# A memset and a wait between the gathers of a group in the message layer

## The chip, the cores and the metric

The kernel runs on one core of a Trainium2 chip. A core has five engines with an instruction stream each: TensorE (PE, with its weight loads shown apart as PEld), VectorE (DVE), ScalarE (ACT), GpSimd (POOL) and SyncE (SP). They meet only through semaphores. Work memory is SBUF with 128 partitions; PE writes to PSUM; tables that are gathered from lie in DRAM. The metric is the time of one execution on the device in microseconds (us), as the median of several runs.

## What is computed

A graph network with 6250 nodes of 96 features and 106250 edges, sorted by their target node: four graph layers, each followed by a sum with its input and a layer norm. The last of the four is the message layer, to which the change belongs. Cut to what matters:

```python
node_feat = _mlp(x, W_node, b_node, g_node, beta_node)
edge_feat = _mlp(edge_attr, W_edge, b_edge, g_edge, beta_edge)
row, col = (edge_index[0], edge_index[1])
message = jnp.concatenate([x[row], x[col], edge_feat], axis=1)
message = _mlp(message, W_msg, b_msg, g_msg, beta_msg)   # h = relu(message @ W + b), then normalized over all edges
agg = jax.ops.segment_sum(message, col, num_segments=node_feat.shape[0])
return agg + node_feat
```

## The kernel before, in words

Edges are taken in groups of 1024: 8 tiles (U = 8) of 128 edges, NG = 104 groups. In the first layers 24 groups are gathered in each of four rounds; GpSimd's `gather` (L822) already sets eight values per partition, the tile `pause`, and waits for that between gathers (L820, L821). The middle layers gather without it (L1437).

In the message layer the product with W_msg is split. The part of the source node, x @ Wsrc, is computed once for all nodes and stored to the DRAM tensor `table`; the part of the target node is stored to `qtable`. For each group g:

- GpSimd issues eight indirect DMAs (L1971), one for each tile: 128 rows of 96 values from `table` into the row buffer `rows[g % 4]`. There are NROW = 4 such buffers. Ahead of the eight it waits until DVE has added the rows of group g - 4 (semaphore q["hs"], L1968), and raises `loop_gate`.
- SP loads the window of `qtable`, 80 rows, when PE has finished the products of an earlier group (L1985, L1986).
- PE, in `step`: `preact` (L2144, L2146) multiplies edge features and the window for the next group; `operands` transposes edge features and one-hot matrices (L2125, L2126, L2130) and multiplies the edge features (L2135) for the group after the next; `sums` (L2158, L2160) adds up the messages of this group by target node. `operands` needs ScalarE's copy L2003 before L2135.
- DVE, in `step`: `add_rows` (L2081) adds the gathered rows to the products; it waits for the products, for ScalarE, and for the eight gathers (semaphore `gathered`). Behind it in DVE's order come `hots` (L2068), `accumulate_sums` (L625, L2089) and the copy of the transposes (L2075).
- ScalarE takes relu and squares of the sum (L2013, L2015) and copies (L2003, L2008, L2020).

The loop over k around this runs once with these inputs, but its bounds are in a register, so the values that are waited for are worked out from k by a register instruction. In the middle of the first layers, rare stray edges are handled in a loop of their own (L827 to L834, and L1420 to L1427): GpSimd copies eight indices (L830, L1423), waits for its copy by a register's value, raises `loop_gate` (L832, L1425), and gathers.

Of the kernel before, what the change touches and what calls it, by code (L numbers as in the profile page):

```python
# [5 lines left out]
def build(nc, x, pairs, weight_rows, edges, tails, mats_dram, rows_dram, bias_rows, cols, w_edge, out, N, E, F, FE):  # L6
# [4 lines left out]
    P, U = 128, 8  # L11
    GE = P * U
    NG = -(-E // GE)
# [34 lines left out]
    NGATH = NG - GFIRST  # L48
# [13 lines left out]
    with ctx:  # L62
        def sb(name, shape, dt=fp32):
            return ctx.enter_context(nc.sbuf_tensor(name, shape, dt))
# [4 lines left out]
        def sem(name):  # L69
            return ctx.enter_context(nc.semaphore(name))  # L70
# [60 lines left out]
        pause = sb("pause", [P, U])  # L131
# [131 lines left out]
        loop_gate = sem("loop_gate")  # L263
# [335 lines left out]
        def passes(eng):  # L599
            return eng.value_load(kcnt[0:1, 0:1], min_val=1, max_val=MAXW)  # L600
# [35 lines left out]
        got, paused = [sem(f"got{i}") for i in range(3)], sem("paused")  # L636
# [11 lines left out]
        ROUNDS = 5  # L648
# [6 lines left out]
        spots[0:2] = [3.5, 4.5]  # L655
        order = sorted([(i + 1.0, 0, i) for i in range(NBLK)] + [(spots[k], 1, k) for k in range(NGATH)])
        UNITS = [(kind == 0, i) for _, kind, i in order]
        SPOT = [[p for p, (is_block, i) in enumerate(UNITS) if is_block == want] for want in (False, True)]

# [1302 lines left out]
        with nc.Block() as block:  # L1962
            @block.gpsimd
            def _(eng):
                K = passes(eng)
                with eng.Fori(0, K) as k:
                    for g in range(NG):
                        eng.wait_ge(q["hs"], k * NG + max(g - 1, 2))  # L1968
                        eng.sem_inc(loop_gate, 1)
                        for u in range(U):  # L1970
                            eng.indirect_dma_start(  # L1971
                                out=rows[g % NROW][:, u, :], out_offset=None, in_=table[:, :],
                                in_offset=bass.IndirectOffsetOnAxis(ap=idx_all[:, g, u:u + 1], axis=0)).then_inc(gathered[g % NROW], 16)
# [366 lines left out]
```

## Time and profile before

| | us |
|---|---|
| median of three runs | 4417.65 |
| lowest and highest | 4399.41, 4431.79 |
| profiled execution: time | 4390.51 |
| profiled execution: span of the trace | 4388.7 |
| TensorE busy in the span | 3545.9 |
| GpSimd busy in the span | 2383.0 |

The profile is one execution on the chip. Rows of the timeline give start, duration, engine, line, operation, output and inputs, and in square brackets for how long the engine sat idle before and what released it; "issue" is time in which the engine waited for nothing that the profile shows, "remote" a wait that could not be put down to one instruction. Register, semaphore and branch instructions don't count as busy and are not in these rows. The end of a matmul is modelled. A gather's row ends when GpSimd has issued it, not when its data have landed. The granted clock is given as a share of 2.4 GHz.

### The profile page before, as it was taken

The numbers are of one execution on the slowest core, as the hardware profiler recorded it, in microseconds if no ns is written. First come the engines' busy times: TensorE is split into PE (matmuls) and PEld (weight loads), VectorE is DVE, ScalarE is ACT, GpSimd is POOL, SyncE is SP. The second block draws the span as 40 slices with busy tenths as digits, with TensorE's granted clock in tenths as the row PEclk, the third lists the DMA queues.
The fourth block names the chain that finished last, engine by engine and source line by source line (L and its number), as shares of the span: only waits on it lengthen the run. The fifth ranks groups of instructions, "written<-read, shape, count | busy, mean of one in ns | idle before, by whom it ended". The sixth has DMA issues, their size and how long they took to land. (4 is left out here: it accounts for less than half of the span.)

```text
span 4388.7 us, 67171 instructions
## 1 busy us (share of the span) xinstructions
PE 3545.9 (81%) x24721; PEld 3029.6 (69%) x24721; DVE 1756.2 (40%) x5367; ACT 1271.3 (29%) x2184; POOL 2383.0 (54%) x3034
## 2 busy tenths in 40 slices
PE   2688987995998698578788678489898998988987
PEld 1466675773776476466666566389888998988987
DVE  6789951333223232355445445622222222222223
ACT  4455540001000000145445445322222222222223
POOL 3645547656575766356666663255555555555550
PEclk8799997997998799689888788655555555555555
DMA  3444455764576466211111111211111111111110
GB/s 124 157 153 172 166 183 185 249 239 152 202 252 222 161 232 230 74 31 39 33 39 36 35 37 62 69 31 32 32 32 32 33 32 32 33 33 32 32 32 23
DMA packets 163590, 436.03 MB, mean 99 GB/s; under 512 B 63497, under 2 KB 105650, under 8 KB 142918
## 3 DMA queue, kind: packets, MB, share of 16 engines
q1 hardware_dynamic: 91528, 303.37, 19.0%
q0 software_dynamic: 71744, 128.42, 11.3%
q8 instruction: 199, 3.26, 0.3%
q14 instruction: 119, 0.97, 0.1%
HBM read 338.11 MB, written 93.49 MB: 98 GB/s over the span
## 5 line engine op out<-in xcount | busy, mean ns | idle before, releaser
L1971 POOL DMA_INDIRECT arena<-table,idx_all x832 | 789.7, 949 | 793.9 <-DVE arena L2081 423.0
L1310 PE MATMUL ps<-arena 128*128 128x288 bf16 x7644 | 1154.5, 297 | 56.4 <-issue 30.4
L1310 PEld LDWEIGHTS ps<-arena 128*128 128x128 bf16 x7644 | 774.9, 102 | 290.6 <-issue 59.9
L822 POOL DMA_INDIRECT work_all<-parts_dram,idx_all x768 | 802.2, 1044 | 233.1 <-issue 115.0
L1437 POOL DMA_INDIRECT arena<-table,idx_all x512 | 525.5, 1026 | 350.3 <-issue 145.0
L2144 PE MATMUL ps<-M,arena 96*128 96x96 f32 x1664 | 556.1, 437 | 18.0 <-issue 16.8
L2144 PEld LDWEIGHTS ps<-M,arena 96*128 96x128 f32 x1664 | 424.5, 312 | 18.4 <-issue 17.0
L2075 DVE COPY arena<-ps 80x1024 bf16<-80x1024 bf16 x104 | 71.4, 687 | 798.3 <-PE ps L2130 554.0
L2146 PE MATMUL ps<-arena 80*128 80x96 bf16 x2496 | 357.0, 274 | 0.0
L1188 PE MATMUL ps<-arena,spare 128*128 128x245 bf16 x975 | 297.6, 312 | 69.4 <-ACT arena L878 31.6
L2146 PEld LDWEIGHTS ps<-arena 80*128 80x128 bf16 x2496 | 342.9, 159 | 6.8
L1675 PE MATMUL ps<-work_all,gathot 128*128 128x245 f32 x1000 | 272.6, 415 | 67.7 <-DVE gathot L1520 36.4
L2003 ACT ACTIVATE arena<-ps 96x256 bf16<-96x256 bf16 x104 | 39.5, 380 | 928.3 <-PE ps L2126 649.3
L878 ACT ACTIVATE arena<-ps 128x980 bf16<-128x980 f32 x234 | 230.9, 990 | 233.5 <-PE ps L1188 210.3
L1681 PE MATMUL ps<-arena,X 128*96 128x250 f32 x980 | 247.9, 400 | 58.5 <-ACT arena L1462 29.7
L987 DVE TENSOR_SCALAR arena<-spare,arena 128x246 bf16<-128x246 f16 x975 | 252.0, 303 | 56.6 <-PE ps L1188 41.1
L1675 PEld LDWEIGHTS ps<-work_all,gathot 128*128 128x128 f32 x1000 | 193.9, 209 | 115.8 <-DVE gathot L1520 59.5
L2160 PEld LDWEIGHTS ps<-arena,work_all 128*96 128x96 f32 x1664 | 255.8, 259 | 0.0
L2160 PE MATMUL ps<-arena,work_all 128*96 128x1 f32 x1664 | 251.8, 281 | 0.0
L1681 PEld LDWEIGHTS ps<-arena,X 128*96 128x96 f32 x980 | 163.1, 175 | 115.2 <-issue 39.9
L820 POOL MEMSET pause<- 128x8 f32 x764 | 93.5, 122 | 231.9 <-PE ps L1236 202.2
L2135 PE MATMUL ps<-arena,w 96*96 96x128 bf16 x832 | 113.0, 317 | 130.0 <-ACT arena L2003 124.7
(382 smaller groups left out, 5259.0 us busy)
## 6 DMA issues: line engine op xcount, KB each, us to landing
arena<-blocks_dram SPq DMA_DIRECT2D x117, 1568.0 KB
blocks_dram<-arena SPq DMA_DIRECT2D x39, 1568.0 KB
arena<-table,idx_all POOLq DMA_INDIRECT x1344
parts_dram<-arena SPq DMA_DIRECT2D x28, 504.0 KB, 3.1
work_all<-parts_dram,idx_all POOLq DMA_INDIRECT x768
ea_dram<-arena SPq DMA_DIRECT2D x1, 4992.0 KB, 13.2
TAB<-ea_dram SPq DMA_DIRECT2D x13, 384.0 KB
arena<-ea_dram SPq DMA_DIRECT2D x1, 4992.0 KB, 15.3
```

Source lines behind the costliest of these rows:

```text
L822: eng.indirect_dma_start(out=gat_rows[kk % 3][:, u, :], out_offset=None, in_=parts_dram[:, :], in_offset=bass.IndirectOffsetOnAxis(ap=idx_ ...
L878: nc.scalar.activation(blk[g % 3][:, :, 4 * j * WN:(4 * j + 4) * WN].rearrange("p b (h d) -> p h b d", h=2), two, ACT.Copy).then_inc(evac, 1)
L987: nc.vector.tensor_scalar(keyhot[t % KEYS], iota_key[:, 0:KWE], key_w[:, t:t + 1], None, ALU.is_equal).then_inc(keys_up, 1)
L1188: nc.tensor.matmul(both[:, :, (v % 2) * WN:(v % 2 + 1) * WN], srchot[(t // 4) % 3][:, t % 4, :], keyhot[t % KEYS][:, 0:KW].rearrange("p (b ...
L1310: last = nc.tensor.matmul(apply_ps[n % 2], blk[m % 3][:, b, :], Hs[:, b, :], start=b == 0, stop=b == NB - 1)
L1437: eng.indirect_dma_start(out=wrows[k % NROW][:, u, :], out_offset=None, in_=table[:, :], in_offset=bass.IndirectOffsetOnAxis(ap=idx_all[:, ...
L1675: nc.tensor.matmul(build_ps[q % 4][:, :, (t % 2) * WN:(t % 2 + 1) * WN], wsrchot[t % WKEYS], wkeyhot[t % WKEYS][:, 0:KW].rearrange("p (b d ...
L1681: last = nc.tensor.matmul(dense_ps(m), X[:, b, :], wadj[:, b, :], start=b == 0, stop=b == NB - 1)
L1971: eng.indirect_dma_start(out=rows[g % NROW][:, u, :], out_offset=None, in_=table[:, :], in_offset=bass.IndirectOffsetOnAxis(ap=idx_all[:, ...
L2144: nc.tensor.matmul(ps23[:, u, 0:F], big[0:F, u * P:(u + 1) * P], mat("Wfeat"), start=True, stop=False)
L2146: last = nc.tensor.matmul(ps23[:, u, 0:F], ohT_sb[:, u, :], qwin[r][0:WIN, part * F:(part + 1) * F], start=False, stop=part == 2)
L2160: last = nc.tensor.matmul(ps[0:F, P:P + 1], sqbuf[r][:, u, :], w_all[:, g, u:u + 1], start=(u == 0), stop=(u == U - 1))
```

## The change

In the message layer GpSimd issues a memset of the tile `pause` (128 x 8 values) before each gather of a group but the first, waits until this memset is complete, and raises `loop_gate`. The count that it waits for starts from the pauses of the first layers.

```diff
                         eng.wait_ge(q["hs"], k * NG + max(g - 1, 2))
                         eng.sem_inc(loop_gate, 1)
                         for u in range(U):
+                            if u:
+                                nc.gpsimd.memset(pause[:, :], 0.0).then_inc(paused, 1)
+                                eng.wait_ge(paused, k * (NG * (U - 1)) + (ROUNDS - 1) * (NGATH * U - 1) + g * (U - 1) + u)
+                                eng.sem_inc(loop_gate, 1)
                             eng.indirect_dma_start(
                                 out=rows[g % NROW][:, u, :], out_offset=None, in_=table[:, :],
                                 in_offset=bass.IndirectOffsetOnAxis(ap=idx_all[:, g, u:u + 1], axis=0)).then_inc(gathered[g % NROW], 16)
```

GpSimd's program before, in the message layer, over a little more than one group; DMA is a gather, in brackets the semaphore that is waited for, and x7 stands for seven in a row:

```order
L1971 DMA arena<-table,idx_all 128x96 x7
L1968 REGISTER_ALU
L1971 DMA arena<-table,idx_all 128x96 [waits q_hs]
L1971 DMA arena<-table,idx_all 128x96 x7
L1968 REGISTER_ALU
```

GpSimd's program of the change at the same place, where one group ends and the next begins; the gather is now L1975:

```order
L1972 MEMSET pause 128x8
L1973 REGISTER_ALU
L1975 DMA arena<-table,idx_all 128x96 [waits paused]
L1968 REGISTER_ALU
L1975 DMA arena<-table,idx_all 128x96 [waits q_hs]
L1972 MEMSET pause 128x8
L1973 REGISTER_ALU
L1975 DMA arena<-table,idx_all 128x96 [waits paused]
```

Seven of the eight gathers now have a memset, a register instruction and a wait ahead of them. Because `loop_gate` is raised there too, the wait stands in a semaphore instruction of its own ahead of the gather, which this list shows in brackets at the gather.

For comparison, two places of GpSimd's program that the change leaves as they are: a pause of the first layers, then the handling of a stray edge.

```order
L820 MEMSET pause 128x8
L822 DMA work_all<-parts_dram,idx_all 128x288 [waits paused]
L827 UNCONDITIONAL_BRANCH
L827 ISA
L830 ISA [waits l_sum]
L830 COPY l_idx_sb<-idx_all 128x8
L831 REGISTER_ALU
L834 DMA arena<-parts_dram,l_idx_sb 128x288 [waits l_idx]
```

The pause of the first layers waits for a constant and has no register instruction; the stray edge has the same order as the new pause, with a copy in the place of the memset.

## Rows read from the trace of the kernel before

**Rows 1.** The page: span, then two groups (busy us, mean ns | idle before).

```profile
span 4388.7 us, 67171 instructions
...
L1971 POOL DMA_INDIRECT arena<-table,idx_all x832 | 789.7, 949 | 793.9 <-DVE arena L2081 423.0
...
L820 POOL MEMSET pause<- 128x8 f32 x764 | 93.5, 122 | 231.9 <-PE ps L1236 202.2
```

**Rows 2.** Table by stretches: busy PE, PEld, DVE, ACT, POOL, clock, DMA, GB/s.

```profile
3500.00:3600.00 100.00, 93.19 (x637) 91.07 (x635) 23.30 (x88) 26.28 (x36) 53.06 (x56) 0.50 0.13 32
```

**Rows 3.** Timeline, DVE and POOL, one group of the message layer.

```profile
3401.32 0.94 DVE L2081 TENSOR_TENSOR arena<-ps,arena 128x768 f32<-128x768 f32 x1
...
3403.07 0.96 POOL L1971 DMA_INDIRECT arena<-table,idx_all  x1 [4.28 <-DVE arena L2081]
...
3404.34 0.94 POOL L1971 DMA_INDIRECT arena<-table,idx_all  x1 [0.30 <-issue]
...
3411.84 0.95 POOL L1971 DMA_INDIRECT arena<-table,idx_all  x1 [0.30 <-issue]
...
3417.08 0.96 POOL L1971 DMA_INDIRECT arena<-table,idx_all  x1 [4.29 <-DVE arena L2081]
...
3425.85 0.95 POOL L1971 DMA_INDIRECT arena<-table,idx_all  x1 [0.30 <-issue]
```

**Rows 4.** Timeline, end of the following group, PE and ScalarE.

```profile
3427.22 1.06 PE L2130 MATMUL ps<-identb,TAB 128*80 128x128 bf16 x8
3428.61 0.38 ACT L2003 ACTIVATE arena<-ps 96x256 bf16<-96x256 bf16 x1 [9.08 <-PE ps L2126]
...
3429.04 1.09 PE L2135 MATMUL ps<-arena,w 96*96 96x128 bf16 x8 [0.76 <-ACT arena L2003]
```

**Rows 5.** Timeline, start of the message layer.

```profile
2816.78 0.94 POOL L1971 DMA_INDIRECT arena<-table,idx_all  x1 [126.97 <-DVEq L2037]
...
2856.35 0.95 POOL L1971 DMA_INDIRECT arena<-table,idx_all  x1 [0.30 <-issue]
2856.39 1.11 ACT L2008 ACTIVATE arena<-ps,col 96x1024 f32<-96x1024 f32 x1 [17.22 <-remote]
...
2864.96 0.69 DVE L2075 COPY arena<-ps 80x1024 bf16<-80x1024 bf16 x1 [24.11 <-PE ps L2130]
```

**Rows 6.** One line's instructions, L2081: ns min/median/max, first and last start.

```profile
L2081 DVE TENSOR_TENSOR arena<-ps,arena x104: 943/944/958, 2865.6 to 4307.8; 128x768 f32<-128x768 f32 x104
```

**Rows 7.** Timeline of POOL, a pause in the first layers.

```profile
1028.63 0.95 POOL L822 DMA_INDIRECT work_all<-parts_dram,idx_all  x1 [3.41 <-DMA parts_dram<-arena]
1029.58 0.12 POOL L820 MEMSET pause<- 128x8 f32 x1
1029.98 0.96 POOL L822 DMA_INDIRECT work_all<-parts_dram,idx_all  x1 [0.27 <-POOL pause L820]
```

**Rows 8.** Timeline of POOL, the two places for stray edges.

```profile
1049.75 0.20 POOL L830 COPY l_idx_sb<-idx_all 128x8 int32 x1
1050.75 0.97 POOL L834 DMA_INDIRECT arena<-parts_dram,l_idx_sb  x1 [0.80 <-issue]
...
1802.57 0.20 POOL L1423 COPY l_idx_sb<-idx_all 128x8 int32 x1 [12.23 <-issue]
...
1803.62 1.00 POOL L1427 DMA_INDIRECT arena<-table,l_idx_sb  x1 [0.85 <-POOL l_idx_sb L1423]
```

**Rows 9.** Timeline of POOL, a longer gap inside a group.

```profile
3009.26 0.95 POOL L1971 DMA_INDIRECT arena<-table,idx_all  x1 [1.87 <-issue]
```

**Rows 10.** Timeline, last gather and last accumulation of the layer.

```profile
4272.43 0.94 POOL L1971 DMA_INDIRECT arena<-table,idx_all  x1 [0.30 <-issue]
...
4318.03 0.23 DVE L625 TENSOR_TENSOR aggX<-aggX,ps 96x80 f32 x1 [4.82 <-PE ps L2160]
```

**Rows 11.** Table by stretches after the last gather (DMA share second from the end).

```profile
4274.40:4275.40 1.00, 0.16 (x2) 0.00 (x0) 0.05 (x1) 0.14 (x1) 0.00 (x0) 0.50 0.45 31
4275.40:4276.40 1.00, 0.71 (x7) 0.71 (x8) 1.00 (x2) 0.24 (x1) 0.00 (x0) 0.50 0.06 11
```

## The prediction

> **What bounds the kernel now.** I read the page first, for the share of the span that the message layer takes. Its gathers, the group L1971, are 832 instructions, 104 groups of edges times eight [rows 1]; the first begins at 2816.78 us [rows 5] and the last at 4272.43 us [rows 10], so this layer is a third of the span of 4388.7 us. Then the table by stretches: in a stretch of 100 us from the middle of the layer TensorE (PE) is busy for 93.2 us at a granted clock of 0.50, which is the lower level of 1.2 GHz, while GpSimd (POOL) is busy for 53 us [rows 2]. That looks like a layer which PE bounds and in which POOL has room to spare. The timeline of one group shows how much room. DVE adds the gathered rows to the products (L2081) at 3401.32 us, POOL is released by that and starts the next eight gathers at 3403.07, one every 1.25 us, and the last ends at 3412.79; before the first gather of the next group POOL sat idle for 4.29 us [rows 3]. So of a period of 14.0 us POOL fills 9.7 and idles 4.3. The period itself is the same throughout: the 104 additions run from 2865.6 to 4307.8 us, 1442.2 / 103 = 14.00 us each [rows 6].
>
> Two further views keep me from calling it purely PE-bound. First, the end of a group: PE ends the transposes L2130 at 3427.22 + 1.06 = 3428.28 us, yet ScalarE's copy L2003, which needs only transposes that PE issued before those, starts at 3428.61, and PE then waits for it for 0.76 us [rows 4]. POOL's burst of that group had ended at 3425.85 + 0.95 = 3426.80 by the same spacing. Second, the start of the layer: POOL issues 32 gathers without a break, the last of them from 2856.35 us, and ScalarE and DVE stand still meanwhile: L2008 starts at 2856.39 after 17.22 us of idleness, L2075 at 2864.96 after 24.11 us [rows 5]. So a run of gathers without a break seems to hold up other engines, some 17 us at the start and up to 0.76 us per group. This is the gain that a pause could bring. Whether it can be collected depends on what the pause does to POOL's own pace.
>
> **The change, part by part.** Nothing is removed. Between the eight gathers of a group POOL gets seven times: a memset of 128 x 8 values, a register instruction that works out the value to wait for, a semaphore instruction that waits until the memset is complete and then raises loop_gate, and the gather. That is 104 x 7 = 728 pauses. No DMA is added and no queue but POOL's is touched. What stands behind the waiting instruction on POOL is only further gathers; who waits for them is DVE, in add_rows (L2081), through gathered.
>
> What does a pause cost on POOL? The trace has the same memset in the first layers: there 764 of them take 122 ns in the mean [rows 1], the memset begins when the gather before it ends, and the next gather starts 0.27 us after the memset, so gather to gather is 1.35 us (1028.63 to 1029.98) [rows 7]. If that were the price here, a pause would add 1.35 - 1.25 = 0.10 us, and POOL's idle 4.3 us per group would hide seven of them. But there the wait is for a constant and rides on the gather itself, as the instruction lists above show. In the message layer the value comes from a register and loop_gate is raised, so a register instruction and a semaphore instruction of their own stand between. That form the trace has too, in the handling of stray edges: a copy by POOL, register instruction, wait for the copy with loop_gate, gather. There POOL idles 0.80 us between the end of the copy and the gather, and 0.85 us in the second place [rows 8]. The same delay shows behind the wait of each group: the addition ends at 3401.32 + 0.94 = 3402.26 and the gather starts 0.81 us later [rows 3]. So I take 0.80 us, from the nearest form, and not the 0.27 us. A gather that starts behind such a wait takes 0.96 us [rows 3] to 0.97 us [rows 8]. One step is then 0.96 + 0.12 + 0.80 = 1.88 us from gather to gather, against 1.25 before.
>
> The Trainium skill (Advanced Engine Details and Errata, Network/Comms) states 50 to 100 ns for reading a semaphore's value from a sequencer. By that figure the step would be an estimated 0.96 + 0.12 + 0.10 = 1.18 us and POOL would keep its idle time. The rows disagree: 0.80 us of idleness, in which the wait had nothing else to wait for. The measurement decides.
>
> POOL's group becomes 7 x 1.88 for the paused gathers plus 1.25 for the first one, which follows a wait that by then is long satisfied: 14.41 us, where it had 9.7 and the loop takes 14.00. That is the point of this change: POOL turns from an engine with 4.3 us to spare into one that is 0.4 us slower than the loop. There are four row buffers, so POOL may run ahead: for group 0 its gathers would be issued by 2816.78 + 14.1 = 2830.9, 35 us before they are needed at 2865.6. That lead melts, because POOL never waits any more: its end is 2816.78 + 104 x 14.41 = 4315.4 us. To this come the single gaps of 1.87 us inside a group, where 0.30 is usual [rows 9]. They recur each 96 gathers, eight in the layer, so 8 x 1.57 = 12.6 us; I keep them. The last gather then ends at about 4328 us. DMA work goes on for about 2 us after the last gather of before (busy 0.45 in the microsecond from 4274.4, 0.06 in the next) [rows 11], so the last addition starts at about 4330, where it was 4307.8 [rows 6]. What follows it up to the last accumulation at 4318.03 [rows 10] I leave as it is. Sum: 4330 - 4308 = +22 us.
>
> The 0.76 us per group and the 17 us at the start may well be freed, since POOL now leaves a break after each gather. They bring nothing, because the layer then ends with POOL: who is early waits for rows in add_rows. In the sum this gain is zero as long as the step is above 1.85 us, worked out next.
>
> The profiled execution took 4390.51 us with a span of 4388.7, 27 us below the median of the three runs shown (4399.41 to 4431.79). On its scale the forecast is 4412 us, on that of the median 4417.65 + 22 = **4440 us**.
>
> **How sharp this is.** Every 0.01 us of the step is 728 x 0.01 = 7.3 us at the end. The change costs nothing at (4307.8 - 2 - 12.6 - 2816.8) / 104 = 14.2 us per group, a step of 1.85 us. A loss of 44 us, 1% (about the least that a measurement of this kernel can tell from no change), needs 1.91 us. A gain of 1% needs 1.79 us. All three lie close together, so the rivals are values of the step with a mechanism for each.
>
> **Rivals.** (1) *No change.* The lead of 35 us and the freed 0.76 us cover the slower POOL, or the gaps of 1.87 us go because POOL no longer hurries: without these 12.6 us the sum is +9 us. For it: in the first layers, with pauses, the rows show no such gap behind a memset [rows 7]. Against: no row shows that gaps go where gathers are the same. 4418 to 4427 us.
>
> (2) *Faster.* The wait costs as little as in the first layers. With a step of 1.35 us POOL's group is 10.7 us; the breaks free the other engines, and the loop goes at PE's own pace, 14.00 - 0.76 = 13.24 us. That saves 103 x 0.76 = 78 us and up to 17 us at the start: 4417.65 - 95 = 4323 us. For it: the stalls of [rows 5], and that the pause leaves breaks. Against: both places in the trace with a register's wait and a gather behind it have 0.80 us and more. It decides below a step of 1.71 us. The skill's figure above would end here too.
>
> (3) *Slower by more than 1%.* The step is that of the second stray place, 0.85 us of idleness and a gather of 1.00 us [rows 8]: 1.00 + 0.12 + 0.85 = 1.97 us, which is 728 x 0.09 = 66 us more, 4506 us. For it: that place gathers from the same table in rows of the same size. Against: it is one sample, the first instruction of its block, and 104 waits in the message layer itself come with 0.8 us.
> The Trainium skill (SBUF — State Buffer, Who interferes with whom) adds a way to the same end: VectorE in a two-port mode locks GpSimd out, so a memset may be held behind L2068. What [rows 1] show is against it: the 764 memsets of the first layers, where DVE is busier, take 122 ns in the mean.
>
> **How the numbers follow.** Forecast (a step of 1.85 to 1.91 us, 0 to +44 us, likeliest +22): 0.60. No change, with a step a little below that or no gaps: 0.13, within 1% too. Faster, by rival 2 or a part of it: 0.09. Slower by over 1%, rival 3: 0.18. So faster 0.09, same 0.73, slower 0.18. The range leaves out the faster case and the upper half of the slower one: 4402 to 4480 us. The forecast's own range is 4418 to 4462 us.
>
> **What would show it.** In the profile after, the gathers of the message layer should stand 1.88 us apart with 0.80 us of idleness put down to the memset, POOL should idle for 0.3 us instead of 4.3 between groups, and DVE's additions should come every 14.4 to 14.5 us and wait for the gathers, at the latest in the last third of the layer. The stall of 17 us at 2839 us should be gone or short; if it is not, a run of gathers is not what causes it. If the step is below 1.79 us or the additions come faster than every 14.0 us, the forecast is wrong by the price of the wait. If the step is right and the time is not, POOL was not the bound.

## The result, and the profile after

The changed kernel took 4459.16 us (median of 18 runs, 4440.94 to 4485.19), the kernel before 4420.33 us (median of 18 runs on the same chip). The ratio is 1.0086, with a 95% interval of 1.0062 to 1.011: on the scale of 4417.65 us a loss of 38 us, between 27 and 49. The forecast was a loss of 22 us, 4440 us, with a range of 4402 to 4480. So the time lies inside the range, and the loss is some 16 us larger than the sum said.

The profiled execution took 4461.11 us. It reached the first gather of the message layer at 2853.86 us, 37 us later than the one of before [rows 5]; nothing ahead of that point is changed, so this is a difference between two executions and no effect of the change; in the kernel before once more, on another chip (under Experiments), that gather starts at 2854.78 us. What the change does is read from that gather on.

The page, two groups of the message layer (busy us, mean ns of one | idle before, releaser); all line numbers behind the new lines are 4 higher, so the gather L1971 is now L1975 and the addition L2081 is L2085:

```profile
L1975 POOL DMA_INDIRECT arena<-table,idx_all x832 | 792.4, 952 | 775.5 <-POOL pause L1972 452.2
...
L2085 DVE TENSOR_TENSOR arena<-ps,arena 128x768 f32<-128x768 f32 x104 | 99.5, 957 | 549.8 <-DMA arena<-table,idx_all 549.8
```

POOL is idle for as long as before (775.5 us against 793.9 [rows 1]), but what ends most of the idleness is now the memset L1972 and no longer DVE's addition. And DVE now sits idle for 549.8 us ahead of the additions until the gathered rows have come.

The timeline of one group, POOL, ScalarE and DVE (start, us, engine line, operation [idle before it <- what ended it]):

```profile
3402.82 0.95 POOL L1975 DMA_INDIRECT arena<-table,idx_all  x1 [0.82 <-POOL pause L1972]
...
3403.77 0.12 POOL L1972 MEMSET pause<- 128x8 f32 x1
...
3404.03 0.38 ACT L2007 ACTIVATE arena<-ps 96x256 bf16<-96x256 bf16 x1 [4.23 <-PE ps L2130]
...
3404.70 0.95 POOL L1975 DMA_INDIRECT arena<-table,idx_all  x1 [0.81 <-POOL pause L1972]
3404.88 0.69 DVE L2079 COPY arena<-ps 80x1024 bf16<-80x1024 bf16 x1 [5.96 <-PE ps L2134]
...
3408.46 0.95 POOL L1975 DMA_INDIRECT arena<-table,idx_all  x1 [0.81 <-POOL pause L1972]
...
3409.72 0.94 POOL L1975 DMA_INDIRECT arena<-table,idx_all  x1 [0.30 <-issue]
...
3411.03 0.96 DVE L2085 TENSOR_TENSOR arena<-ps,arena 128x768 f32<-128x768 f32 x1 [5.46 <-DMA arena<-table,idx_all]
...
3412.24 0.74 PE L2148 MATMUL ps<-M,arena 96*128 96x96 f32 x2 [2.79 <-DVE arena L2085]
...
3413.94 0.95 POOL L1975 DMA_INDIRECT arena<-table,idx_all  x1 [3.16 <-issue]
```

Gather to gather is 3404.70 - 3402.82 = 1.88 us, 0.95 of work, 0.12 of memset and 0.81 of idleness. Between two groups POOL idles for 0.30 us (before the gather at 3409.72), where it had 4.29 [rows 3]. The addition waits for the group that ended with the gather of 3408.46, and PE in turn waits 2.79 us for the addition. Two more things stand here. The copies of ScalarE (L2007) and DVE (L2079), which answer to L2003 and L2075 of before, now start between the gathers; in the kernel before they started after the last one [rows 4]. And the last row shows the long gap that recurs every 96 gathers: 3.16 us of idleness behind the memset, where 0.81 is usual (a gap in the kernel before is in [rows 9]).

The stretch that answers to [rows 2] (busy PE, PEld, DVE, ACT, POOL, granted clock, DMA share, GB/s):

```profile
3500.00:3600.00 100.00, 82.52 (x627) 81.61 (x627) 22.60 (x84) 26.60 (x35) 56.99 (x102) 0.59 0.13 31
```

PE, which waits more, is busy for 82.5 us in place of 93.2, at a mean granted clock of 0.59 in place of 0.50, the lower of its two levels.

Start and end of the layer, and the additions' own row (ns min/median/max, first and last start):

```profile
2853.86 0.94 POOL L1975 DMA_INDIRECT arena<-table,idx_all  x1 [132.33 <-DVEq L2041]
...
2872.39 1.72 POOL L1975 DMA_INDIRECT arena<-table,idx_all  x1 [0.81 <-POOL pause L1972]
...
2877.84 1.11 ACT L2012 ACTIVATE arena<-ps,col 96x1024 f32<-96x1024 f32 x1 [1.83 <-issue]
...
2886.41 0.69 DVE L2079 COPY arena<-ps 80x1024 bf16<-80x1024 bf16 x1 [8.72 <-PE ps L2134]
...
4376.61 0.95 POOL L1975 DMA_INDIRECT arena<-table,idx_all  x1 [0.81 <-POOL pause L1972]
...
4388.64 0.23 DVE L625 TENSOR_TENSOR aggX<-aggX,ps 96x80 f32 x1 [7.20 <-PE ps L2164]
```

```profile
L2085 DVE TENSOR_TENSOR arena<-ps,arena x104: 943/958/959, 2887.0 to 4380.3; 128x768 f32<-128x768 f32 x104
```

From the first gather to the last addition the layer takes 4380.3 - 2853.9 = 1526.4 us, and took 4307.8 - 2816.8 = 1491.0 [rows 5, 6]: 35.4 us more, which is the loss of the comparison. It is made of two pieces of opposite sign. The first addition comes 33.1 us after the first gather, where it took 48.8: 15.7 us gained, because the standstill of 17 us at the start is down to 1.83 us (L2012). Each of the 103 periods behind it takes (4380.3 - 2887.0) / 103 = 14.50 us in place of 14.00: 51 us lost.

### The profile page after: what moved, and what is told of

It reads as the page before. It is cut to its first block and busy times, and to the rows that moved or that the text cites. A ratio compares the mean times of both kernels' runs of the same rounds, so it can differ in the third digit from the quotient of the medians.

```text
span 4459.3 us, 69355 instructions
## 1 busy us (share of the span) xinstructions
PE 3491.6 (78%) x24721; PEld 2970.3 (67%) x24721; DVE 1755.8 (39%) x5367; ACT 1281.5 (29%) x2184; POOL 2461.8 (55%) x3762
## 3 DMA queue, kind: packets, MB, share of 16 engines
q1 hardware_dynamic: 91528, 303.37, 18.8%
## 5 line engine op out<-in xcount | busy, mean ns | idle before, releaser
L1310 PE MATMUL ps<-arena 128*128 128x288 bf16 x7644 | 1175.2, 299 | 86.1 <-issue 60.7
L1975 POOL DMA_INDIRECT arena<-table,idx_all x832 | 792.4, 952 | 775.5 <-POOL pause L1972 452.2
L2148 PE MATMUL ps<-M,arena 96*128 96x96 f32 x1664 | 585.7, 455 | 281.6 <-DVE arena L2085 279.0
L2148 PEld LDWEIGHTS ps<-M,arena 96*128 96x128 f32 x1664 | 443.7, 326 | 288.6 <-issue 287.2
L2150 PE MATMUL ps<-arena 80*128 80x96 bf16 x2496 | 370.0, 282 | 0.0
L2150 PEld LDWEIGHTS ps<-arena 80*128 80x128 bf16 x2496 | 358.9, 165 | 7.6
L2085 DVE TENSOR_TENSOR arena<-ps,arena 128x768 f32<-128x768 f32 x104 | 99.5, 957 | 549.8 <-DMA arena<-table,idx_all 549.8
L2079 DVE COPY arena<-ps 80x1024 bf16<-80x1024 bf16 x104 | 71.4, 687 | 614.1 <-PE ps L2134 357.6
L2017 ACT ACTIVATE TAB<-arena 128x768 f32<-128x768 f32 x104 | 87.6, 842 | 529.5 <-DVE arena L2085 529.5
L1007 DVE TENSOR_REDUCE spare<-ps 125x96 f32<-125x288 f32 (+1 forms) x126 | 57.3, 455 | 414.2 <-remote 199.0
L1519 DVE TENSOR_SCALAR work_all<-spare,TAB 128x246 f32<-128x246 f16 x500 | 181.6, 363 | 91.8 <-PE ps L1675 52.1
```

The costliest lines, as they stand in the source:

```text
L1310: last = nc.tensor.matmul(apply_ps[n % 2], blk[m % 3][:, b, :], Hs[:, b, :], start=b == 0, stop=b == NB - 1)
L1519: nc.vector.tensor_scalar(wkeyhot[t % WKEYS], iota_key[:, 0:KWE], wkey[:, t:t + 1], None, ALU.is_equal)
L1975: eng.indirect_dma_start(out=rows[g % NROW][:, u, :], out_offset=None, in_=table[:, :], in_offset=bass.IndirectOffsetOnAxis(ap=idx_all[:, ...
L2148: nc.tensor.matmul(ps23[:, u, 0:F], big[0:F, u * P:(u + 1) * P], mat("Wfeat"), start=True, stop=False)
L2150: last = nc.tensor.matmul(ps23[:, u, 0:F], ohT_sb[:, u, :], qwin[r][0:WIN, part * F:(part + 1) * F], start=False, stop=part == 2)
```

## Experiments

The theory after this reading: POOL is the bound, and what makes it so is the form of the wait. A second question came up with the copies that start between the gathers: what did set the 14.00 us of the kernel before, and can that be had without the price? Each diff below is against the changed kernel. "Additions" is the mean distance of the 104 additions in the profiled execution, worked out from first and last start as above. Kernels that wait for a constant are right for the single pass that these inputs need. Each ratio is against the kernel before on the same chip; the chips differ (the kernel before took 4500.09 us on that of the first four runs, 4412.44, 4407.73 and 4492.54 on the others). The first four runs and the last (three pauses) are from one chip, of which there is no trace of the kernel before, so its period there is not known. The memsets alone and loop_gate alone, which take the time of the kernel before within the interval, have additions every 14.25 and 14.20 us there, against 14.00 of the kernel before on another chip. So additions are to be compared within a chip, and kernels of different chips by their ratios.

### One pause per group

```diff
-                            if u:
+                            if u == 4:
...
-                                eng.wait_ge(paused, k * (NG * (U - 1)) + (ROUNDS - 1) * (NGATH * U - 1) + g * (U - 1) + u)
+                                eng.wait_ge(paused, k * NG + (ROUNDS - 1) * (NGATH * U - 1) + g + 1)
```

> Only the pause ahead of the fifth gather of each group is left, in the same form (memset, register instruction, semaphore instruction, gather). Theory (POOL's pace set the time of the changed kernel: seven steps of 1.88 us make its group 14.41 us, longer than the loop's 14.00): POOL's group is 7 x 1.25 + 1.88 = 10.6 us, POOL idles for about 3.4 us per group again, additions come every 14.0 us or faster, and the time is that of before or less, 4345 to 4418 us on the scale of the median 4417.65; the gain is whatever a burst of eight cost the other engines, up to 0.72 us per group. Rival (a pause disturbs the other engines wherever it stands, or a burst costs nothing): additions every 14.0 us or slower, 4418 us or more.

Ratio 0.9925, 0.9893 to 0.9957 (its 95% interval, as in all that follow). Additions every 14.01 us, POOL's idleness ahead of a burst 3.8 us. Taking away six pauses of seven takes away the loss, and leaves a gain of 0.75%. ScalarE's copy starts inside the burst (between the start of its first gather and the end of its last) in 28 of the 104 groups. One where it does (timeline):

```profile
3604.44 0.95 POOL L1975 DMA_INDIRECT arena<-table,idx_all  x1 [0.81 <-issue]
...
3605.69 0.94 POOL L1975 DMA_INDIRECT arena<-table,idx_all  x1 [0.30 <-issue]
...
3606.94 0.94 POOL L1975 DMA_INDIRECT arena<-table,idx_all  x1 [0.30 <-issue]
3607.62 0.38 ACT L2007 ACTIVATE arena<-ps 96x256 bf16<-96x256 bf16 x1 [7.94 <-PE ps L2130]
```

### Seven pauses that wait for a constant

```diff
-                                eng.wait_ge(paused, k * (NG * (U - 1)) + (ROUNDS - 1) * (NGATH * U - 1) + g * (U - 1) + u)
-                                eng.sem_inc(loop_gate, 1)
+                                eng.wait_ge(paused, (ROUNDS - 1) * (NGATH * U - 1) + g * (U - 1) + u)
```

> All seven pauses stay, but the value waited for is a constant, which is right for the one pass that these inputs need, and loop_gate isn't raised in the pause, so that the wait rides on the gather. Theory (the 0.80 us is the price of the register's wait in an instruction of its own): the step is 1.35 us as in the first layers, POOL's group 10.7 us, POOL no longer the bound, additions every 13.24 to 14.00 us, 4323 to 4418 us. Rival (a gather behind a memset costs 0.80 us in this layer in any form): step 1.88 us, additions every 14.4 to 14.5 us, 4440 to 4460 us.

Ratio 0.9994, 0.9961 to 1.0027; additions every 14.15 us. The timeline of a burst and of what follows it:

```profile
3599.76 0.95 POOL L1974 DMA_INDIRECT arena<-table,idx_all  x1 [3.63 <-DVE arena L2084]
...
3608.76 0.12 POOL L1972 MEMSET pause<- 128x8 f32 x1
3609.14 0.95 POOL L1974 DMA_INDIRECT arena<-table,idx_all  x1 [0.27 <-issue]
...
3611.47 0.38 ACT L2006 ACTIVATE arena<-ps 96x256 bf16<-96x256 bf16 x1 [10.07 <-remote]
```

The idleness between memset and gather is 0.27 us, the step 1.34, as in the first layers [rows 7]. So the 0.80 us does not belong to a gather behind a memset, it belongs to the wait's form. With it the loss is gone, and POOL idles for over 3.6 us per group. But there is no gain, and the 14.00 us or less that was expected of the additions did not come: in 89 of 104 groups the copy (L2006) still comes after the burst, here 3611.47 - 3599.76 = 11.71 us after its first gather.

### The memsets alone, and loop_gate alone

```diff
+                        eng.wait_ge(paused, k * (NG * (U - 1)) + (ROUNDS - 1) * (NGATH * U - 1) + g * (U - 1))
                         eng.sem_inc(loop_gate, 1)
...
-                                nc.gpsimd.memset(pause[:, :], 0.0).then_inc(paused, 1)
-                                eng.wait_ge(paused, k * (NG * (U - 1)) + (ROUNDS - 1) * (NGATH * U - 1) + g * (U - 1) + u)
-                                eng.sem_inc(loop_gate, 1)
+                                nc.gpsimd.memset(pause[:, u:u + 1], 0.0).then_inc(paused, 1)
```

> The seven memsets stay (of one column each, 128 x 1, instead of 128 x 8), the wait between a memset and the gather behind it is taken away; that all seven are complete is waited for once, ahead of the next group. Theory (the wait is the price, the memset is cheap): gathers stand 1.25 to 1.4 us apart, POOL's group is at most 10.9 us, and the time is that of before, 4400 to 4425 us, because gathers still follow one another without a break. Rival (the gather behind a memset is what is late): step 1.88 us, 4440 to 4460 us.

Ratio 1.0022, 0.9985 to 1.0058. The step stays at 1.25 us:

```profile
3605.20 0.12 POOL L1973 MEMSET pause<- 128x1 f32 x1
3605.51 0.94 POOL L1974 DMA_INDIRECT arena<-table,idx_all  x1 [0.19 <-issue]
```

The memset's 0.12 us lies inside the 0.30 us that POOL idles between two gathers anyway: 0.12 + 0.19.

```diff
-                                nc.gpsimd.memset(pause[:, :], 0.0).then_inc(paused, 1)
-                                eng.wait_ge(paused, k * (NG * (U - 1)) + (ROUNDS - 1) * (NGATH * U - 1) + g * (U - 1) + u)
                                 eng.sem_inc(loop_gate, 1)
```

> Only the raising of loop_gate is left between the gathers, a semaphore instruction that waits for nothing; no memset, no wait. Theory in its first form (a semaphore instruction of its own between two gathers costs the 0.80 us): gathers 1.7 to 1.8 us apart, POOL's group 13.2 to 13.7 us, additions every 14.0 us or less, 4345 to 4420 us. In its second form (the 0.80 us is what passes from a wait's release to the gather): gathers 1.25 to 1.3 us apart and the time of before, 4410 to 4425 us.

Ratio 1.0034, 0.9988 to 1.008; gathers 1.25 us apart with 0.30 of idleness. A semaphore instruction that has nothing to wait for costs nothing here, which is the second form of the theory. Together the three runs leave the waiting semaphore instruction, or the register instruction ahead of it, as what costs 0.54 us of each step (0.81 - 0.27). The last run below separates these two.

### The kernel before once more, and what sets its 14.00 us

> The kernel before once more, for a trace from the same chip as the other runs: additions every 14.0 to 14.3 us, ScalarE's copy 11.5 to 11.7 us after the first gather of a burst. Every theory expects the same.

Additions every 14.00 us. The timeline from three groups: ScalarE's copy L2003, the transposes L2126 that it reads, PE's next step L2135, and SP's load of the window (L1986) behind the products L2146 that it waits for:

```profile
2999.88 0.31 PE L2126 MATMUL ps<-identb,arena 128*96 128x128 bf16 x1
...
3001.43 0.38 ACT L2003 ACTIVATE arena<-ps 96x256 bf16<-96x256 bf16 x1 [9.14 <-PE ps L2126]
3001.86 1.09 PE L2135 MATMUL ps<-arena,w 96*96 96x128 bf16 x8 [0.81 <-ACT arena L2003]
...
3017.92 0.95 POOL L1971 DMA_INDIRECT arena<-table,idx_all  x1 [4.34 <-DVE arena L2081]
...
3024.56 0.45 PE L2146 MATMUL ps<-arena 80*128 80x96 bf16 x3
...
3024.91 0.31 PE L2126 MATMUL ps<-identb,arena 128*96 128x128 bf16 x1
...
3029.47 0.38 ACT L2003 ACTIVATE arena<-ps 96x256 bf16<-96x256 bf16 x1 [9.10 <-remote]
3029.56 0.32 SPq L1986 DMA_DIRECT2D arena<-qtable  x1
...
3029.90 1.09 PE L2135 MATMUL ps<-arena,w 96*96 96x128 bf16 x8 [3.11 <-ACT arena L2003]
3030.17 0.94 DVE L2081 TENSOR_TENSOR arena<-ps,arena 128x768 f32<-128x768 f32 x1
...
3031.92 0.95 POOL L1971 DMA_INDIRECT arena<-table,idx_all  x1 [4.31 <-DVE arena L2081]
```

In the first group PE is done with L2126 at 3000.19 and the copy follows 1.24 us later. Two groups on PE ran faster and was done at 3025.22, and the copy still came at its usual time, 4.25 us later; PE then waited 3.11 us. The copy is 28.04 us behind the one two groups earlier, 14.02 per group. So PE does not set the period, however busy it is. Two stretches of this trace, one period each, say the same (busy PE, PEld, DVE, ACT, POOL, granted clock, DMA share, GB/s):

```profile
3084.00:3098.00 14.00, 13.24 (x92) 12.94 (x92) 3.23 (x12) 3.69 (x5) 7.57 (x9) 0.50 0.16 33
3098.00:3112.00 14.00, 12.76 (x110) 12.02 (x109) 3.24 (x12) 3.69 (x5) 7.55 (x9) 0.62 0.16 33
```

The clock is 0.50 in the first and 0.62 in the second, and the additions start at 3087.41, 3101.41 and 3115.40 us, 14.00 and 13.99 apart.

The copy comes 3029.47 - 3017.92 = 11.55 us after the first gather of the burst; DVE's copy starts with it, the addition 0.70 us after it (3030.17), and the addition's end, 0.94 us later, releases the next burst, which starts after 0.81 us (3031.92). The round is 11.55 + 0.70 + 0.94 + 0.81 = 14.00 us: it runs through POOL's burst and not through PE. That the 11.55 us belong to the burst, and are no fixed time behind the addition, shows in the eight groups with a long gap: there the second gather comes 2.83 us after the first in place of 1.26, and the copy 12.8 us after it.

SP's load is held as well: the products that it waits for ended at 3024.56 + 0.45 = 3025.01 us, and it starts at 3029.56. ScalarE, DVE and SP go on within 0.1 us of each other, each of them behind another of PE's steps, so none of them is held by waiting for another.

### A longer step, cheaply: two, three, four, six and eight memsets

```diff
-                                nc.gpsimd.memset(pause[:, :], 0.0).then_inc(paused, 1)
-                                eng.wait_ge(paused, k * (NG * (U - 1)) + (ROUNDS - 1) * (NGATH * U - 1) + g * (U - 1) + u)
-                                eng.sem_inc(loop_gate, 1)
+                                for j in range(8):
+                                    nc.gpsimd.memset(pause[:, j:j + 1], 0.0).then_inc(paused, 1)
+                                eng.wait_ge(paused, (ROUNDS - 1) * (NGATH * U - 1) + 8 * (g * (U - 1) + u))
```

(with 2, 3, 4 and 6 in the place of 8 in the others)

> As the kernel with waits on constants, with two memsets (128 x 1 each) in place of one in every pause: step 0.95 + 2 x 0.12 + 0.27 = 1.46 us, POOL's group 7 x 1.46 + 1.25 = 11.5 us. Before this run the rows say: ScalarE's copy of the next group's operands starts 11.5 to 11.7 us after the first gather of a burst, whether the gathers are 1.25 us apart or 1.34. Theory (each gather occupies something that the other engines need for about 11.6 / 8 = 1.45 us, and they get through only where that backlog is gone): at the edge, additions every 13.5 to 14.2 us, ratio 0.985 to 1.000. Rival (the copies wait for the last gather of the burst, and 1.4 us more): additions every 0.81 + 11.2 + 2.1 + 0.94 = 15.0 us, ratio 1.02.

Ratio 0.998, 0.9943 to 1.0017; step 1.36 us, additions every 13.94 us. Inconclusive by itself: the step is shorter than the 1.46 us it was meant to be, because a further memset of one column costs 0.025 us and not 0.12.

> Three memsets in every pause, wait on a constant: step 1.58 us, POOL's group 12.3 us. Theory (backlog of about 1.45 us per gather): the copies of ScalarE and DVE start inside the burst, additions come every 13.0 to 13.5 us, ratio 0.973 to 0.985, faster than both kernels. Rival (the copies wait for the last gather): 0.81 + 12.0 + 2.1 + 0.94 = 15.8 us per group, ratio 1.035. Second rival (only a hole of 0.8 us lets them through): as the first rival.

Ratio 0.9965, 0.9921 to 1.0009; step 1.39 us in place of 1.58, additions every 13.80 us. The expected gain did not come, for the same reason: the step did not get past 1.44. What it does show is against the first rival: POOL's burst is about 1 us longer than before, and yet in the 72 groups where the copy comes behind the burst it starts no later than before, 11.66 us after the first gather (3597.99 to 3609.65 in one of them). It also speaks against copies that wait until the gathered rows have landed. From that copy on to the next burst the DMA view of this kernel still shows ten packets of the gathers' queue, q0 (packets, MB, share of 16 engines), where the kernel before has none behind its copy of 3029.47 (in 61 of 69 such groups, counted in the trace, packets of q0 end after the copy):

```profile
q0 software_dynamic: 10, 0.00, 0.2%
```

> Four memsets in every pause, wait on a constant: step 1.70 us, POOL's group 13.2 us. Theory (backlog): copies start inside the burst, but POOL's own pace is the bound again: additions every 13.2 to 13.4 us, ratio 0.976 to 0.985. Rival (the copies wait for the last gather): 0.81 + 12.9 + 2.1 + 0.94 = 16.7 us per group, ratio 1.055.

Ratio 0.9835, 0.9775 to 0.9895; step 1.41 us, additions every 13.45 us. Faster than both kernels, though by a step below the 1.44 us that I had put as the edge.

> Six memsets in every pause, wait on a constant. In the runs with two, three and four, each further memset made the step only 0.025 to 0.03 us longer (1.36, 1.39, 1.41 us), so the step should be 1.46 us and POOL's group 11.5 us. Theory (each gather keeps other engines out for about 11.55 / 8 = 1.44 us; the copies pass once the step is longer): the copies of ScalarE and DVE start inside the burst in nearly all groups, additions every 13.0 to 13.4 us, ratio 0.970 to 0.983. Rival (the copies have to wait for the burst's end and got through with four memsets for another reason): additions every 13.8 us or more, ratio 0.993 or more.

Ratio 0.9771, 0.972 to 0.9822; step 1.47 us, additions every 13.37 us. The ratio is within the theory's range and far from the rival's, but DVE's copy starts inside the burst in only 48 groups of 104, and not in nearly all.

> Eight memsets in every pause, wait on a constant: step 1.51 us, POOL's group 11.9 us. Theory (backlog of 1.44 us per gather): as with six or a little better, additions every 12.8 to 13.3 us, ratio 0.965 to 0.980. Rival (burst's end): 0.81 + 11.5 + 1.4 + 0.94 = 14.7 us, ratio 1.015.

Ratio 0.9548, 0.9502 to 0.9594 (4215.27 us against 4407.73); step 1.53 us, additions every 12.28 us, better than expected. The timeline of a stretch, with both copies between gathers:

```profile
3506.23 0.94 POOL L1975 DMA_INDIRECT arena<-table,idx_all  x1 [0.27 <-issue]
...
3507.10 0.38 ACT L2007 ACTIVATE arena<-ps 96x256 bf16<-96x256 bf16 x1 [5.72 <-issue]
3507.17 0.31 POOL L1973 MEMSET pause<- 128x1 f32 x8
...
3507.76 0.94 POOL L1975 DMA_INDIRECT arena<-table,idx_all  x1 [0.27 <-issue]
...
3509.18 0.69 DVE L2079 COPY arena<-ps 80x1024 bf16<-80x1024 bf16 x1 [7.94 <-PE ps L2134]
3509.28 0.94 POOL L1975 DMA_INDIRECT arena<-table,idx_all  x1 [0.27 <-issue]
3509.79 0.94 DVE L2085 TENSOR_TENSOR arena<-ps,arena 128x768 f32<-128x768 f32 x1
```

The pause is 0.58 us here (0.31 of memsets, 0.27 of idleness), and PE, whose matmuls per 100 us were 637 [rows 2], now does 689 to 764. Two stretches of this kernel, columns as above:

```profile
3000.00:3100.00 100.00, 92.55 (x764) 91.25 (x763) 28.94 (x106) 31.78 (x44) 80.98 (x505) 0.62 0.17 37
3300.00:3400.00 100.00, 94.12 (x689) 92.48 (x689) 23.66 (x88) 29.16 (x40) 80.70 (x521) 0.53 0.17 36
```

### Pauses of the changed form, but fewer

```diff
-                            if u:
+                            if u % 2:
...
-                                eng.wait_ge(paused, k * (NG * (U - 1)) + (ROUNDS - 1) * (NGATH * U - 1) + g * (U - 1) + u)
+                                eng.wait_ge(paused, k * (NG * 4) + (ROUNDS - 1) * (NGATH * U - 1) + g * 4 + u // 2 + 1)
```

> The pauses of the changed kernel, with register and loop_gate, ahead of every second gather only (four per group in place of seven): two gathers take 1.88 + 1.25 = 3.13 us, POOL's group 4 x 1.88 + 4 x 1.25 = 12.5 us. Theory (backlog of 1.44 us per gather, 2.88 for two): gone by 0.25 us in every second pause, the copies start inside the burst, POOL is no longer the bound, additions every 12.9 to 13.5 us, ratio 0.968 to 0.985: faster than both kernels, with a wait that holds for any number of passes. Rival (the copies pass only where every gather is followed by a break): additions every 0.81 + 12.2 + 0.94 + 1.6 = 15.6 us, ratio 1.03.

Ratio 0.9637, 0.9583 to 0.9692 (4245.49 us against 4407.73), additions every 12.60 us, and the copies start inside the burst in all groups but one. The page, the additions:

```profile
L2085 DVE TENSOR_TENSOR arena<-ps,arena 128x768 f32<-128x768 f32 x104 | 99.5, 957 | 376.3 <-DMA arena<-table,idx_all 376.3
```

They wait 376.3 us for the gathers, so POOL is still the bound, but at 12.6 us per group (4 x 1.88 + 4 x 1.25 = 12.5) and not at 14.41. That POOL would no longer be the bound was expected and did not come; the gain is larger than expected all the same. That is the changed kernel with three pauses less, good for any number of passes, and it beats both.

```diff
-                            if u:
+                            if u in (2, 4, 6):
...
-                                eng.wait_ge(paused, k * (NG * (U - 1)) + (ROUNDS - 1) * (NGATH * U - 1) + g * (U - 1) + u)
+                                eng.wait_ge(paused, (ROUNDS - 1) * (NGATH * U - 1) + g * 3 + u // 2)
```

> Pauses ahead of the third, fifth and seventh gather only, with loop_gate raised in an instruction of its own as in the changed kernel, but waiting for a constant (right for one pass): the register instruction is gone, the semaphore instruction stays. Theory on the price (the semaphore instruction of its own behind the memset costs the 0.80 us): paused steps 1.88 us, the others 1.25; POOL's group 3 x 1.88 + 5 x 1.25 = 11.9 us. Then by the backlog of 1.44 us per gather, two gathers take 3.13 us against 2.88, the copies start inside the burst, and additions come every 11.9 to 12.5 us: ratio 0.943 to 0.960, the fastest that a wait of this form allows. Rival (the register instruction is the price): paused steps 1.35 us, bursts of 10.0 us, two gathers take 2.60 us against 2.88, the copies stay behind the burst, additions every 13.9 to 14.2 us, ratio 0.99 to 1.01.

Ratio 0.9664, 0.9624 to 0.9704. The price is settled (timeline of POOL):

```profile
3504.54 0.12 POOL L1972 MEMSET pause<- 128x8 f32 x1
3505.47 0.95 POOL L1975 DMA_INDIRECT arena<-table,idx_all  x1 [0.81 <-issue]
```

0.81 us without any register instruction: it is the wait that stands in a semaphore instruction of its own. The time is a miss: additions every 12.69 us, not 11.9 to 12.5. DVE's copy still starts behind the burst in 17 groups, so three pauses free the copies less often than four; why is not shown. I had counted on POOL's shorter group alone.

### The kernels side by side

The copies were counted in the trace: starts of ScalarE's and of DVE's copy from the start of the first gather of a burst to the end of its last, of 104 each. The mean step is that within a group, without the eight long gaps; a usual step, as given above, is up to 0.04 us shorter. Kernels with a * ran on the chip of the first four runs.

| kernel | mean step us | ScalarE, DVE inside | additions every us | ratio |
|---|---|---|---|---|
| before once more | 1.25 | 2, 1 | 14.00 | 1 |
| loop_gate alone * | 1.25 | 1, 1 | 14.20 | 1.0034 |
| memsets alone * | 1.26 | 5, 1 | 14.25 | 1.0022 |
| one pause * | 1.34 | 28, 10 | 14.01 | 0.9925 |
| constant, 1 memset * | 1.34 | 15, 2 | 14.15 | 0.9994 |
| constant, 2 | 1.36 | 32, 19 | 13.94 | 0.998 |
| constant, 3 | 1.39 | 32, 16 | 13.80 | 0.9965 |
| constant, 4 | 1.43 | 75, 38 | 13.45 | 0.9835 |
| constant, 6 | 1.48 | 87, 48 | 13.37 | 0.9771 |
| three pauses * | 1.54 | 100, 87 | 12.69 | 0.9664 |
| constant, 8 | 1.57 | 102, 103 | 12.28 | 0.9548 |
| four pauses | 1.62 | 104, 103 | 12.60 | 0.9637 |
| changed kernel | 1.89 | 103, 104 | 14.50 | 1.0086 |

Two opposite effects cross. The longer the step, the more copies get through during the burst; past 1.5 us most or nearly all do, and the period falls by 1.3 to 1.7 us. From there on a longer step only makes POOL's own group longer, until at 1.88 us it costs more than all that was gained. What holds the copies while gathers follow closely is not shown: about 11.6 us from the first gather, for 8 gathers at 1.25 to 1.39 us, fits an estimate of 11.6 / 8 = 1.45 us of some shared resource per gather, but the copies begin to pass gradually, from 1.34 us on, and not at an edge, and no run here names the resource.

## Why the prediction was right, point by point

- **The step of 1.88 us** held to the hundredth, and with it POOL's group and its 0.30 us of idleness between groups. It was the nearest form, and not the nearest operation, that gave the price: the memset of the first layers [rows 7] has the same instruction and a third of the delay. The Trainium skill (Advanced Engine Details and Errata, Network/Comms) states 50 to 100 ns for reading a semaphore's value; the rows with an instruction of its own for the wait say 0.81 us, with the wait on the gather 0.27 us, and the measurement decides.
- **POOL as the bound** was right, and so was the direction. The additions wait for gathers from the sixth group on, and not only in the last third, since the shorter standstill at the start let DVE begin 15.7 us sooner: at the first addition POOL had issued 33.1 / 14.41 = 2.3 groups, and not the 48.8 / 14.41 = 3.4 that the old start would have given.
- **"I keep them"**, 8 x 1.57 = 12.6 us for the long gaps, was the term that was mis-sized. They recur at the same places, every 96 gathers, but each costs 3.16 - 0.81 = 2.35 us in place of 1.57: 18.8 us, 6.2 more. Another 6.3 us, which the prediction had no term for, are steps that took longer than the sum's 1.88 and 1.25, 3.2 of them in the first five groups (the gather of 1.72 us at 2872.39). Gathers from first start to last end were put at 104 x 14.41 + 12.6 = 1511.2 us and took 4376.61 + 0.95 - 2853.86 = 1523.7. That and a landing of 2.7 us in place of 2 make 13 of the 16 us that were missing; the tail (next point) takes 1.8 back, and what remains lies within the interval of the ratio.
- **The tail** from last addition to last accumulation was left as it is, 10.2 us; it took 4388.64 - 4380.25 = 8.4.
- **The stall at the start** is gone, as the theory of the burst asked, and brought nothing at the end of a layer that POOL sets.
- **Rival 2's working failed.** It said that a step of 1.35 us, as in the first layers, frees the others and gives 4323 us, and that it decides below 1.71 us. With 1.34 us (wait on a constant) the time is that of before. The price of 0.76 us per group for the burst, read from PE's wait [rows 4], was also far too small: PE was late itself in that group, so only the end of the hold showed. The group of 3024.91 above, in which PE was early, shows over 4 us. So the gain that the prediction set at nothing, as the layer ends with POOL, was right for a step of 1.88 us, but its size was not known: past 1.5 us it was 1.3 to 1.7 us per group. "The loop goes at PE's own pace, 14.00 - 0.76 = 13.24 us" should have read: the period does not move when PE gets faster, so PE does not set it. The faster kernels run at 12.28 and 12.60 us.
- **Rivals 1 and 3** did not come: the long gaps grew and did not vanish, and the step was not 1.97 us. DVE does hold up a memset now and then, which the prediction took to be ruled out by the first layers: of the 728 memsets L1972 the median is 0.12 us, but 15 took over 0.15 us, up to 0.46 (at 2871.13 us), each of them while DVE ran L2072 or L2059 and L2060. Together that is 1.8 us, too little to matter here.

## What to carry to other kernels

Price a pause by the form of its wait, not by its work: look in the trace for the same order of instructions, with the wait in the same place. If a period stays the same while the clock of the busiest engine changes, that engine does not set it; look for what comes at a fixed time after something else. And a break between instructions can have a best length: here seven breaks of 0.93 us lose 0.9%, four of them or seven of 0.58 us gain 3.6% and 4.5%.

## What the runs showed of the hardware that was not expected

Gathers 1.25 us apart keep ScalarE's and DVE's copies and SP's load back until about 11.6 us after the first of eight, even when what they wait for is ready 4 us earlier and POOL's own burst ends at 9.7 or, with steps of 1.39 us, at 10.7 us. It is not everything that is held: earlier in a burst ScalarE and DVE do begin instructions (DVE's L625 at 3021.07 us, 3.15 us into the burst that began at 3017.92). A memset of 128 x 1 that follows another directly costs 0.025 us on POOL (four take 0.20, eight 0.31). A semaphore instruction that finds nothing to wait for between two gathers costs nothing, one that waits for a memset just issued delays the gather by 0.81 us, and the same wait on the gather itself by 0.27. The long gap of POOL comes every 96 gathers by count, whatever their distance (only with three pauses were four of the eight short, 0.2 us beyond the usual), and was longer behind a pause in an instruction of its own (2.35 us beyond the usual) than between bare gathers (1.57).
